# Compressed attention with late projections: VectorE takes the value rows first and the residual of the keys behind the subtraction

**Profile.** One profiled execution on the slowest core, in us unless ns is written; L12 is line 12 of the kernel. 1 busy time (PEld: TensorE's weight loads), 2 busy tenths in 40 slices (PEclk: granted clock), 3 DMA queues, 4 the chain that ended last, 5 costly groups with the idle time before them and its releaser, 6 DMA issues.

```text
span 787.4 us, 14132 instructions
## 1 busy us (share of the span) xinstructions
PE 692.4 (88%) x5055; PEld 367.1 (47%) x5055; DVE 604.1 (77%) x1233; ACT 349.6 (44%) x616; POOL 215.3 (27%) x331
## 2 busy tenths in 40 slices
PE   4998887889788989779898998999889999999993
PEld 2533444434444434345455554555444554555551
DVE  6996658878777799677776777777278989999950
ACT  2174323434333433225454554545623243548566
POOL 2025123544444544334001000110380446200000
PEclk9999989989887999969999999999999999999997
DMA  6003222443333359335655566661000000001011
GB/s 240 0 1 106 59 55 63 115 98 74 76 88 78 82 135 255 89 93 162 162 166 159 139 167 159 168 158 38 11 1 0 1 0 1 1 21 41 20 42 41
DMA packets 52519, 66.22 MB, mean 84 GB/s; under 512 B 10590, under 2 KB 48226, under 8 KB 50594
## 3 DMA queue, kind: packets, MB, share of 16 engines
q1 hardware_dynamic: 49282, 43.08, 20.8%
q10 hardware_dynamic: 3168, 22.24, 10.2%
HBM read 43.03 MB, written 21.57 MB: 82 GB/s over the span
## 4 chain that ended last, share of the span: by engine, by line
PE 46%; DVE 23%; issue 8%; ACT 7%; DMA 5%; POOL 1%; DVEq 0%; POOLq 0%; ACTq 0%
PE banks L947 12%; PE banks L887 5%; PE banks L871 5%; PE banks L849 4%; DVE AC L1165 4%; DVE mx L1353 4%; DMA Q<-nT 4%; PE banks L902 3%; DVE wn L1417 2%; DVE sm L1368 2%; DVE X L1445 2%; PE banks L775 2%; PE banks L833 2%; PE banks L703 1%; DVE SEB L1356 1%
## 5 line engine op out<-in xcount | busy, mean ns | idle before, releaser
L1059 ACT ACTIVATE P<-banks 126x480 f32<-126x480 f32 (+2 forms) x196 | 99.8, 521 | 123.2 <-PE banks L871 99.3
L1417 DVE TENSOR_REDUCE wn<-banks 128x4 f32<-128x728 f32 x112 | 101.9, 913 | 38.6 <-PE banks L849 37.5
L947 PE MATMUL banks<-FP,PTB 128*128 128x392 f32 x384 | 129.5, 493 | 2.1 <-DVE c L1448 1.2
L1165 DVE SCALAR_TENSOR_TENSOR AC<-XT,vec,AC 128x1540 f32<-128x1540 f32 (+5 forms) x48 | 117.9, 2461 | 1.1
L947 PEld LDWEIGHTS banks<-FP,PTB 128*128 128x128 f32 x384 | 72.7, 190 | 56.8 <-DVE FP L1485 2.1
L542 POOL TENSOR_TENSOR SEB<-SEB,rg 112x392 f32<-112x392 f32 x112 | 61.2, 567 | 112.3 <-DVE rg L1375 112.3
L1034 ACT ACTIVATE SEB<-SEB 112x424 f32<-112x424 f32 x56 | 31.2, 557 | 113.8 <-DVE SEB L1356 113.8
L887 PE MATMUL banks<-P,Vw 126*17 126x120 f32 (+2 forms) x1568 | 73.4, 260 | 0.0
L797 PE MATMUL banks<-PTB,VP 106*128 106x448 f32 x112 | 54.6, 576 | 6.3 <-issue 3.7
L512 POOL TENSOR_TENSOR pk<-pr,pk 128x434 bf16<-128x434 f32 (+1 forms) x42 | 47.6, 1134 | 43.8 <-DVE pk L1268 43.8
L775 PE MATMUL banks<-Af,XT 128*112 128x424 f32 x112 | 54.8, 573 | 0.0
(11 more groups left out here) (232 smaller groups left out, 1197.7 us busy)
## 6 DMA issues: line engine op xcount, KB each, us to landing
k_parts<-pk SPq DMA_DIRECT2D x84, 108.5 KB, 3.4
Vw<-v_rows SPq DMA_DIRECT2D x84, 66.9 KB
q_parts<-pk SPq DMA_DIRECT2D x42, 112.0 KB, 2.3
K<-k_parts ACTq DMA_DIRECT2D x7, 651.0 KB, 5.9
v_rows<-vst SPq DMA_DIRECT2D x14, 263.5 KB
X<-in_x SPq DMA_DIRECT2D x2, 1568.0 KB, 8.4
out_y<-zs SPq DMA_DIRECT2D x8, 392.0 KB, 2.4
K<-k_parts ACTq DMA_DIRECT2D x7, 434.0 KB, 3.7
```

Source lines behind the costliest of these rows:

```text
L947: last = mm(bank(2 + place_in_unit, C, ZPIX), WT[:, dy, part, C * grp:C * (grp + 1)], D[:, part, QROWS * q + dy:QROWS * (q + 1) + dy, :].r ...
L1059: a(P[q % 4][0:BKEYS[b], 0:4 * BQ[b]], PS[0:BKEYS[b], 4 + q % 2, 0:4 * BQ[b]], ACT.Exp).then_inc(sem("w_exp"), 1)
L1165: return ve.scalar_tensor_tensor(out=o, in0=src(ro + dy, rn, co + dx, cn), scalar=v(wcol + t), in1=o, op0=ALU.mult, op1=ALU.add)
L1417: ve.tensor_reduce(dst, src, AX.X, ALU.max, negate=True).then_inc(sem("w_slot_read"), 1)
```

**Old kernel.**

- median of 3 runs: 790.55 us (788.78 to 792.57)
- the profiled execution: 789.22 us, its span 787.4 us
- TensorE matmul busy: 692.4 us, 88% of the span
- VectorE busy: 604.1 us, 77%
- ScalarE busy: 349.6 us, 44%
- GpSimd busy: 215.3 us, 27%
- mean granted clock of TensorE: 0.954

**Reference program.**

```python
# x: 2 images, 128 channels, 56 x 56, after a depthwise 3x3 convolution; Q = its 3136 pixels per image
blk = mean of x over 8 x 8 blocks                        # 49 per image
idx = top_k(scores(blk), 4); K_sel = blk[idx]
y_cmp = _mha(Q, blk, blk, ...)                           # 8 heads of 16, 49 keys
y_sel = _mha(Q, K_sel, K_sel, ...)                       # 8 heads of 16, 4 keys
k = _lin(patches, wk_w[2], wk_b[2])                      # 7 x 7 window of every pixel
v = _lin(patches, wv_w[2], wv_b[2])
y_win = softmax(q . k * scale) . v, then a projection
g = softmax(_lin(_ln(Q), g_w, g_b))
y = g[..., 0:1] * y_cmp + g[..., 1:2] * y_sel + g[..., 2:3] * y_win + Q
# then a gated MLP with a depthwise convolution, a residual and a layer norm
```

**Modification.** In VectorE's step the value rows stand at the head instead of near the end, and the residual stands behind the subtraction instead of at the head. The other engines' programs are the same.

```diff
             def c_body(i, tail):
                 for k in range(CLAG if tail else CB):
-                    for n in late_jobs(CB * i + k - 1):
-                        residual(n)
+                    if CB * i + k - 1 in vlate_at:
+                        value_rows(vlate_at[CB * i + k - 1])
                     s = at(i, k, 0, CB, CT)
                     if s:
...
                             last = ve.tensor_tensor(groups(Sx[r % 2], ty), groups(ps, ty), ..., ALU.subtract)
                         last.then_inc(sem("c_sub"), 1)
+                    for n in late_jobs(CB * i + k - 1):
+                        residual(n)
                     if CB * i + k == 0:
                         gates_scaled()
...
                         ve.tensor_tensor(xs, PS[:, 4 + img, 0:BAND], xs, ALU.add).then_inc(sem("c_added"), 1)
-                    if CB * i + k - 1 in vlate_at:
-                        value_rows(vlate_at[CB * i + k - 1])
                     for n in late_jobs(CB * i + k - 1):
                         second_part(n)
```

**Outcome.** The kernel now needs 2.4% less time.

The kernel takes 769.97 us in the median of 4 runs (767.97 to 771.56), beside 790.41 us of the kernel before (788.78 to 792.57). The ratio is 0.9762, with a 95% interval of 0.9731 to 0.9792. The profiled execution has a span of 768.3 us, for 787.4 us before.

A forecast was written before the change was run, and what follows sets the result against it. With neither TensorE nor VectorE full in the compressed attention, waits between them were taken as the bound: 790.5 - 11 (value rows) - 5.6 (residual) - 2 (clock) = 772 us, range 764 to 783.

The forecast's parts named there:

- 11 us for the value rows: Compressed attention: rows first empty the bank before TensorE comes, ending its 11.6 us of waits and VectorE's 11.7 without scores.
- 5.6 for the residual: VectorE's 14 waits on ScalarE's second copy, 15.0 us: behind the subtraction about 0.4 of 1.02 us is won per wait.
- 2 for the clock: TensorE in the compressed attention, mean clock 0.89: fewer waits give back about 2 us on the path, an estimate.
- only waits could change: Compressed attention: nothing is added or removed, two VectorE jobs change places, so the gain can only come from waits.
- The floor of 130.20 us: VectorE's busy time in the compressed attention's 161.05 us: the gain's other end, saving 30 us, held out of reach.
- The stages behind should just shift: The tail and the window attention behind the compressed attention should just shift; no gain or loss was counted there.
- The way to end slower: Residual's 0.61 us delays sums and normalization in 28 steps, bank waits stay: 796 us; slower by over 0.5% given 0.02.

The follow-up runs named there:

- the four other kernels: Groups of values apart (784.89 us); both moves, residual behind the sums (776.96); without third parts, the kernel before (787.67) and value rows moved alone (778.85).

**Why the time came out where it was forecast, though two terms of the sum were wrong.**

The main cause first. In the kernel before, VectorE's subtraction of two copies of a late projection (the residual, 28 of them in 40 steps) stood between ScalarE's second copy and VectorE's next maximum. In the steps with a residual and no value rows this closed a ring over two engines: subtraction, exponential, three copies on ScalarE, residual, maximum, next subtraction. One such ring took 3.97 us, nearly without a gap, where VectorE's own work in such a step is 2.83 us. VectorE waited 15.0 us in all for ScalarE. With the residual alone moved behind the subtraction, the kernel took 777.78 us for 788.61 (ratio 0.9868, 0.9827 to 0.9908) and the 40 steps 149.30 us for 164.01. Of these 14.7 us, 12.6 are in the 24 steps without value rows. The value rows' move to the head of the step adds the rest on top of that: both together took 769.97 us for 790.41 (ratio 0.9762, 0.9731 to 0.9792) and 142.21 us in the 40 steps.

**The time.** 772 us was forecast, in a range of 764 to 783; 769.97 was measured. The sum was of 11 us for the value rows, 5.6 for the residual and 2 for the clock. That it fits is in part luck: the first term was too large and the second too small.

**The value rows: 11 us were counted, as a gain of their own. This step failed.** That their old place cost 11.7 us of missing scores is true, and these waits did go. But moved alone they won nothing: 791.0 us, ratio 1.0034 (1.0007 to 1.0061). The forecast held that only waits could change, as no work is added. But VectorE, no longer starved, met GpSimd instead. Its residuals went from 17.4 to 30.0 us in total; the long ones took 1.60 us for 0.60 while GpSimd finished a normalization and made the third part of an earlier projection. With the third parts left out of both kernels, the value rows' move was worth 8.8 us (787.67 to 778.85; 5.0 of the 40 steps by the traces) and the residuals took 17.6. With the residual behind the subtraction the price is smaller: from 16.8 to 22.2 us, against 13.2 us of waits for scores that go. So on top of the residual's move the value rows brought 7.1 us in the 40 steps (149.30 to 142.21).

**The residual: 5.6 us were counted.** The mechanism was right, and no residual waits after the change. The size was off: alone it shortened the 40 steps by 14.7 us and the kernel by 788.61 - 777.78 = 10.8. The forecast took one of the 14 waits, of 1.02 us, where the scores were ready 0.4 us before the maximum started, and let 0.4 us of each wait count. At 7 of the 14 waits the scores had been ready for 1.4 us or more (1.87 us in one of them), so the whole wait could be won there. Taken wait by wait, the same reckoning on the trace before gives 8.6 us. For the rest there is an argument and no run of its own: TensorE's scores wait for an earlier subtraction, and its next projection for ScalarE's copy, so that an earlier subtraction also moves the scores forward.

**The clock: 2 us were counted on the path.** The granted clock of the 40 steps rose from 0.89 to 0.98, and the same 524 matmuls took 129.45 us for 141.69. How much of these 12.2 us was on the path was not isolated. With the value rows moved alone the clock rose too, to 0.94, and the matmuls took 136.42 us, but the 40 steps got only 1.0 us shorter. In the changed kernel VectorE, at 136.74 busy of 142.21 us, has the longer work there.

**The floor of 130.20 us, VectorE's busy time in the stretch that the forecast took,** did not stay: over the 40 steps the busy time went from 133.06 to 136.74, as the residuals lengthened by 4.8 us beside GpSimd. A busy time is not a floor where an instruction gets longer when it moves.

**The stages behind should just shift.** Nearly: 23.2 us were ahead at the start of the window attention and 19.8 at its first output. TensorE had a lower clock there, 0.83 for 1.00 in the second 20 us of that stage. From the forty-first maximum to the first output it is 92.15 us before and 95.6 after the change. With the residual moved alone and with the value rows moved alone it is 94.1 each, and the clock of those second 20 us is 0.91. In the four other kernels the clock is 1.00 there and the distance 92.2 to 93.1. So the loss goes with the clock, and not with how much shorter the stage before it got: the value rows alone hardly shortened it, and with the third parts left out as well it was 10.8 us shorter and nothing was lost. Why the clock was lower in three of them is open.

**The way to end slower**, the residual holding up sums, normalization and transposes, for 796 us: it did not come. TensorE waited 3.9 us in 4 waits for GpSimd's normalization in the changed kernel's 40 steps, for 1.0 in 2 before, with no score missing for it.

The collision is what the Trainium skill describes on its page "SBUF — State Buffer", section "Who interferes with whom": a VectorE instruction with two SBUF inputs contends with a GpSimd instruction that reads SBUF, and one of them waits out the other. The trace agrees: in the two collisions looked at, the residual, with both inputs in SBUF, ends 0.46 and 0.47 us after GpSimd's instruction does. The same section counts casts in a two-port mode among the instructions that contend. With the residual put behind the row sums, the rounding, a cast, took 0.806 us on average for 0.466, beside GpSimd's normalization; which mode it ran in no run shows.

**What to carry to other kernels.**

Look for the ring before the single wait: where an engine's step is longer than its own work (3.96 us for 2.83 here), and links on two engines follow one another without a gap, take out the link that others need not wait for. Put it behind the last instruction whose result another engine is waiting for. A step of the same length need not be the same ring: the 4.06 us of a step with value rows were VectorE's own work. When one example is to stand for many waits, look at several: the scores were 0.4 us ahead in one, 1.87 in another. Do not add up waits as gains of their own: of two moves, one was worth nothing without the other (791.0 us for 788.61). And when an engine's order changes, check the mean duration of its instructions, not only its idle time, above all of those that read two tensors while GpSimd works.

**What the runs showed of the hardware that was not expected.**

- VectorE's subtraction of two SBUF tensors (128 x 434) took 0.60 us alone and in most collisions 1.15 or 1.60 us, when it began while GpSimd was at work; with the value rows moved alone, its mean over 28 was 1.071 us. Maxima and subtractions out of the banks stayed at 0.65 to 0.67 us for a pair beside the same GpSimd work.
- The loser can be either engine: with the residual first, GpSimd's third part took up to 1.35 us for 1.01, and a pair of normalizations 1.51 us for 1.04 to 1.19 when a residual was running as it began and a rounding followed.
- TensorE's wait for a bank cost what VectorE then missed, not its own length: 9.3 us of waits cost VectorE 1.5 us with the groups of values one step apart, and 11.6 us cost 11.7 before.
